# Expert outputs stored in eight planes by pick instead of accumulated in three sums, in an adaLN attention and mixture-of-experts layer

### Which function is being tuned?

```python
# B, S, H = 4, 256, 256; E, K, C, I = 64, 8, 128, 96
h = _layernorm(x) * (1 + ca) + sa
x = x + ga * attn(h, Wq, bq, Wk, bk, Wv, bv, Wo, bo)
h = (_layernorm(x) * (1 + cb) + sb).reshape(-1, H)
topw, topi = top_k(softmax(h @ router_weight.T), K)
topw = topw / sum(topw)
# pos = rank of the pick among all picks of its expert; dropped if pos >= C
xe = zeros(E, C, H).at[topi, pos].set(h)
g, u = split(xe @ gate_up_proj)
ye = (silu(g) * u) @ down_proj
y = sum over k of topw[k] * ye[topi[k], pos[k]]
x = x + gb * y
```

### What was edited?

- Each token row gets 64 more bytes: for each expert, an int8 count of the token's picks up to and including that expert, begun with its number of picks among the last 6 experts. VectorE makes it with a reduction and a scan over 64 experts per token tile. Token numbers become floats from -1024 up.
- The three sums become eight planes of 1024 x 256 floats. The place of an expert's output row is count x 1024 + (token - 1024), worked out by VectorE in one instruction per expert. Rows out of bounds are skipped. The stores are plain; none waits for another, and each ring buffer has its own semaphore.
- By the count, plane k is complete after expert 50 + k. Each plane (1 MB) is loaded then, plane 7 in four pieces.
- The experts that TensorE adds fall from 9 to 6; those stored rise from 55 to 58.
- GpSimd folds planes 0 to 2, the gate gb and the residual x; VectorE folds planes 3 to 6, the PSUM banks, GpSimd's part and plane 7.
- Eight planes are filled with zeros (8 MB) instead of three sums (3.4 MB), after the first expert weights instead of ahead of them.
- A slot buffer is loaded anew once the output of its expert is out (before: once its rows were transposed and its three columns copied). The last 8 experts have slot buffers of their own.

```diff
-    ROW = H + 4
-    NACC = 3
+    ROW = H + 4 + E // 4
-    NPICK = 9
+    NPICK = 6
     ADDED = E - NPICK
+    READY = ADDED - K
+    LATE = E - 8
-    sums = [nc.dram_tensor(f"sum{a}", [ACCROWS, H], FP32, kind="Internal").ap() for a in range(NACC)]
+    planes = nc.dram_tensor("planes", [K * TOK, H], FP32, kind="Internal").ap()
...
-            for a in range(NACC):
-                sp.dma_start(sums[a].rearrange("(n p) h -> p n h", p=P),
-                             zero_row[:, None, 0:H].broadcast_to([P, ACCROWS // P, H])).then_inc(s_fill, 16)
             for e0 in range(0, EARLY, GRP):
                 load_experts(e0, GRP, s_ew)
             load_experts(EARLY + ANYTIME, E - EARLY - ANYTIME, s_ew)
+            for k in range(K):
+                sp.dma_start(planes[k * TOK:(k + 1) * TOK, :].rearrange("(n p) h -> p n h", p=P),
+                             zero_row[:, None, 0:H].broadcast_to([P, TOK // P, H])).then_inc(s_fillp, 16)
...
                 if not first:
-                    sp.wait_ge(v_meta, e - GRP + 1)
-                    sp.wait_ge(p_xeT, e - GRP + 1)
-                sp.dma_start(xe[:, j, :], slot_rows.rearrange("(e c) r -> c e r", c=CAP)[:, e, :]).then_inc(xe_ld[j], 16)
+                    sp.wait_ge(v_ye, e - GRP + 1)
+                sp.dma_start(xe[:, j, :], slots_by_expert[:, e, :]).then_inc(xe_ld[j], 16)
...
-            for a in fold_order:
-                sp.wait_ge(added[a], 16 * adds_before(ADDED, a))
-                for b in range(B):
-                    sp.dma_start(part[:, a, b, :, :],
-                                 sums[a][b * S:(b + 1) * S, :].rearrange("(t p) h -> p t h", p=P)
-                                 ).then_inc(sum_ld[a][b], 16)
+            for e in range(READY - RING + 1, READY):
+                sp.wait_ge(moved[e % RING], 16 * uses(e))
+
+            for k in range(K):
+                e = READY + k
+                sp.wait_ge(moved[e % RING], 16 * uses(e))
+                plane = planes[k * TOK:(k + 1) * TOK, :].rearrange("(n p) h -> p n h", p=P)
+                if k < K - 1:
+                    sp.dma_start(part[:, k, :, :], plane).then_inc(plane_ld[k], 16)
+                else:
+                    for b in range(B):
+                        ts = slice(TPB * b, TPB * b + TPB)
+                        sp.dma_start(part[:, k, ts, :], plane[:, ts, :]).then_inc(last_ld[b], 16)
...
-            def add_expert(e):
-                a = sum_of(e)
+            pool.wait_ge(s_fillp, 16 * K)
+
+            def move_expert(e):
                 pool.wait_ge(v_ye, e + 1)
-                where = bass.IndirectOffsetOnAxis(ap=meta[:, 2, e:e + 1].bitcast(U32), axis=0)
-                if adds_before(e, a):
-                    pool.wait_ge(added[a], 16 * adds_before(e, a))
-                    pool.indirect_dma_start(sums[a], where, ye_ring[e % RING], None,
-                                            compute_op=ALU.add).then_inc(added[a], 16)
-                else:
-                    pool.indirect_dma_start(sums[a], where, ye_ring[e % RING], None).then_inc(added[a], 16)
+                pool.indirect_dma_start(planes, bass.IndirectOffsetOnAxis(ap=where[:, e:e + 1], axis=0),
+                                        ye_ring[e % RING], None, bounds_check=last_slot,
+                                        oob_is_err=False).then_inc(moved[e % RING], 16)
...
+            pool.wait_ge(plane_ld[0], 16)
+            pool.wait_ge(plane_ld[1], 16)
+            link(nc.gpsimd.tensor_tensor(part[:, 0, :, :], part[:, 0, :, :], part[:, 1, :, :], ALU.add))
+            pool.wait_ge(plane_ld[2], 16)
+            link(nc.gpsimd.tensor_tensor(part[:, 0, :, :], part[:, 0, :, :], part[:, 2, :, :], ALU.add))
+            for b in range(B):
+                ts = slice(TPB * b, TPB * b + TPB)
+                link(nc.gpsimd.tensor_tensor(part[:, 0, ts, :], part[:, 0, ts, :],
+                                             gbB[:, b:b + 1, :].broadcast_to([P, TPB, H]), ALU.mult))
+            nc.gpsimd.tensor_tensor(part[:, 0, :, :], part[:, 0, :, :], x_sb[:, :, :], ALU.add).then_inc(g_fold, 1)
...
+                link(V.tensor_reduce(own_picks[:, a], sel[:, a, ADDED:E], AX.X, ALU.add))
+                for t in ts:
+                    link(V.tensor_tensor_scan(rows_of(b)[:, t, H + 4:ROW].bitcast(I8), onesb[:, 0:E], sel[:, t, :],
+                                              own_picks[:, t:t + 1], ALU.mult, ALU.add))
...
-                if not last_:
-                    dve.wait_ge(xe_ld[j], 16 * (s // GRP) + 16)
-                    V.tensor_copy(meta[:, 0:3, s:s + 1],
-                                  xe[:, j, H:H + 3].rearrange("p (c o) -> p c o", o=1)).then_inc(v_meta, 1)
+                if s < ADDED:
+                    wait_rows_in(dve, s)
+                    got = rows_in(s)
+                    V.scalar_tensor_tensor(where[:, s:s + 1], got[:, H + 4:ROW].bitcast(I8)[:, s:s + 1], float(TOK),
+                                           got[:, H + 2:H + 3], ALU.mult, ALU.add).then_inc(v_where, 1)
...
                     if s - 3 >= RING:
-                        a = sum_of(s - 3 - RING)
-                        dve.wait_ge(added[a], 16 * adds_before(s - 3 - RING + 1, a))
+                        dve.wait_ge(moved[(s - 3) % RING], 16 * uses(s - 3 - RING))
...
+            dve.wait_ge(plane_ld[3], 16)
+            for k in range(4, K - 1):
+                link(fold(k))
             for b in range(B):
-                dve.wait_ge(sum_ld[whole][b], 16)
-                if b < 2:
-                    link(add_late(b))
-            for a in fold_order[1:-1]:
-                for b in range(B):
-                    link(add_sum(b, a))
+                ts = slice(TPB * b, TPB * b + TPB)
+                dve.wait_ge(p_late, b + 1)
+                link(V.tensor_tensor(part[:, 3, ts, :], part[:, 3, ts, :],
+                                     bank[b][:, :].rearrange("p (t h) -> p t h", t=TPB), ALU.add))
+                link(gated(3, b))
+            dve.wait_ge(g_fold, 1)
+            link(V.tensor_tensor(part[:, 3, :, :], part[:, 3, :, :], part[:, 0, :, :], ALU.add))
             for b in range(B):
-                link(add_sum(b, fold_order[-1]))
-                if b >= 2:
-                    link(add_late(b))
-                gated(b).then_inc(v_out, 1)
+                ts = slice(TPB * b, TPB * b + TPB)
+                dve.wait_ge(last_ld[b], 16)
+                link(gated(K - 1, b))
+                V.tensor_tensor(x_sb[:, ts, :], part[:, 3, ts, :], part[:, K - 1, ts, :], ALU.add).then_inc(v_out, 1)
```

More of the change, by code:

```diff
@@ L15, in adaln_moe_program @@
     FP32, BF16, FP16 = mybir.dt.float32, mybir.dt.bfloat16, mybir.dt.float16
-    I32, U32 = mybir.dt.int32, mybir.dt.uint32
+    I32, U32, I8 = mybir.dt.int32, mybir.dt.uint32, mybir.dt.int8
     ACT, ALU, AX = mybir.ActivationFunctionType, mybir.AluOpType, mybir.AxisListType
@@ L66, in adaln_moe_program @@
         ident = cst[:, 0:P]
-        tok = sb("tok", [P, B * TPB + 1], I32)
+        tok = sb("tok", [P, B * TPB + 1])
         router_sb = sb("router_sb", [P, HC, E])
@@ L74, in adaln_moe_program @@
         NXE = 8
-        stage = sb("stage", [P, NXE * (ROW + 5) + 2 * HC * CAP + 6 * I + 2 * CAP + 224 + 5 * H])
+        stage = sb("stage", [P, NXE * (ROW + 1) + 2 * HC * CAP + 6 * I + 2 * CAP + 64 + 5 * H])
         def region(whole, at, limit):
@@ L103, in adaln_moe_program @@
         gatew = ffn([NXE])
-        meta = ffn([4, E])
+        where = ffn([E], U32)
         ye_more = ffn([5, H])
@@ L182, in adaln_moe_program @@
         sum8 = sb("sum8", [P, TPB])
+        own_picks = sb("own_picks", [P, TPB])
         sel = early([TPB, E], BF16)
@@ L275, in adaln_moe_program @@
         xe_ld = [sem(f"slot_rows_loaded{j}") for j in range(NXE)]
-        v_meta = sem("meta_copied")
+        v_where = sem("places_ready")
+        late_ld = [sem(f"late_slot_rows_loaded{j}") for j in range(NXE)]
+        s_fillp = sem("planes_filled")
         p_xeT = sem("xeT_in_bank")
@@ L293, in adaln_moe_program @@
         p_late = sem("late_outputs_in_banks")
-        added = [sem(f"added{a}") for a in range(NACC)]
-        sum_ld = [[sem(f"sums_loaded{a}_{b}") for b in range(B)] for a in range(NACC)]
+        moved = [sem(f"moved_from_buffer{r}") for r in range(RING)]
+        plane_ld = [sem(f"plane_loaded{k}") for k in range(K - 1)]
+        last_ld = [sem(f"last_plane_loaded{b}") for b in range(B)]
+        g_fold = sem("gpsimd_folded")
         v_out = sem("out_ready")
@@ L300, in adaln_moe_program @@
         groups = [[par + 8 * half + 2 * i for i in range(4)] for par in range(2) for half in range(2)]
-        part = arena[:, 0:NACC * B * TPB * H].rearrange("p (a b t h) -> p a b t h", a=NACC, b=B, t=TPB)
-        late = region(arena, NACC * B * TPB * H, EARLY * EW)
+        part = arena[:, 0:K * B * TPB * H].rearrange("p (k n h) -> p k n h", k=K, h=H)
+        late = region(arena, K * B * TPB * H, 41 * EW)
+        xe_late = late([NXE, ROW])
```

(80 more changed lines are left out.)

7 lines of the change are left out of this document (3 added, 4 removed).

### What does the profiler show before the change?

How to read it: one execution, slowest core, us unless ns; L and a number is a source line. 1 busy time by engine, 2 the same in 40 slices (tenths; PEclk the granted TensorE clock), 3 DMA queues, 4 the chain that set the end, 5 groups by cost and what they waited for, 6 DMA issues and landing times.

```text
span 322.7 us, 7107 instructions
## 1 busy us (share of the span) xinstructions
PE 281.8 (87%) x2092; PEld 209.3 (65%) x2092; DVE 200.6 (62%) x619; ACT 159.0 (49%) x462; POOL 158.1 (49%) x156
## 2 busy tenths in 40 slices
PE   6999999899989899858656759899999999999990
PEld 3477577466746675646423349788888888778880
DVE  3396777778677957852332005667677678992186
ACT  3438198328743584443513015566666666692000
POOL 2710000004455354646677713788887688888200
PEclk9589999999999999798875978999999999999997
DMA  6980399999999998912499943799999989766972
GB/s 219 279 275 1 55 348 335 353 382 241 290 297 266 298 263 261 237 50 98 117 333 265 259 134 106 136 161 157 165 165 154 189 151 150 114 67 75 224 240 97
DMA packets 63496, 64.60 MB, mean 200 GB/s; under 512 B 4909, under 2 KB 60402, under 8 KB 63472
## 3 DMA queue, kind: packets, MB, share of 16 engines
q1 hardware_dynamic: 52768, 49.06, 55.1%
q0 software_dynamic: 10704, 15.24, 25.3%
HBM read 35.93 MB, written 28.84 MB: 201 GB/s over the span
## 4 chain that ended last, share of the span: by engine, by line
PE 60%; DVE 10%; issue 9%; ACT 7%; DMA 6%; another core or an unknown queue 5%; POOL 1%; SPq 1%; ACTq 0%; DVEq 0%
PE bank L1240 12%; PE bank L1254 7%; PE bank L916 6%; PE bank L1231 4%; PE bank L976 3%; PE bank L928 2%; PE bank L1022 2%; PE bank L1248 2%; PE bank L947 2%; PE bank L992 2%; PE bank L990 2%; DMA arena<-sum 2%; DVE arena L1616 2%; PE bank L944 2%
## 5 line engine op out<-in xcount | busy, mean ns | idle before, releaser
L584 POOL DMA_INDIRECT slot_rows<-stage x48 | 47.7, 994 | 39.3 <-issue 7.5
L1240 PE MATMUL bank<-arena,stage 128*128 (+1 forms) x256 | 55.2, 339 | 3.7 <-ACT stage L817 3.7
L1240 PEld LDWEIGHTS bank<-arena,stage 128*128 128x128 f32 x256 | 41.9, 197 | 4.9 <-ACT stage L817 4.0
L602 POOL DMA_INDIRECT sum<-kz,stage x26 | 40.2, 1545 | 8.8 <-issue 6.2
L1254 PE MATMUL bank<-arena,stage 96*128 (+1 forms) x128 | 40.3, 397 | 0.0
L817 ACT ACTIVATE stage<-bank 128x256 f32<-128x256 f32 x64 | 24.4, 383 | 28.7 <-remote 15.9
L1382 DVE TENSOR_REDUCE rmax<-bank 128x2 f32<-128x512 f32 (+1 forms) x48 | 30.6, 685 | 5.5 <-PE bank L947 5.0
L1574 DVE SCALAR_TENSOR_TENSOR stage<-stage,bank 128x96 f32<-128x96 f32 x64 | 16.2, 254 | 28.4 <-ACT stage L827 19.2
L571 POOL COPY stage<-slot_idx 128x16 uint32<-128x16 uint32 x2 | 0.4, 196 | 58.9 <-DVE slot_idx L1466 58.9
L602 POOL DMA_INDIRECT sum<-stage x17 | 26.3, 1546 | 6.0 <-issue 4.1
L916 PE MATMUL bank<-arena 128*128 128x512 f32 (+1 forms) x64 | 25.7, 526 | 2.9 <-ACT arena L632 2.9
(11 more groups left out here) (199 smaller groups left out, 606.3 us busy)
## 6 DMA issues: line engine op xcount, KB each, us to landing
slot_rows<-zero_row SPq DMA_DIRECT2D x8, 1040.0 KB, 12.6
stage<-slot_rows SPq DMA_DIRECT2D x64, 130.0 KB
arena<-in_gate_up SPq DMA_DIRECT2D x8, 768.0 KB
sum<-zero_row SPq DMA_DIRECT2D x3, 1152.0 KB, 12.6
arena<-in_down SPq DMA_DIRECT2D x4, 768.0 KB
arena<-sum SPq DMA_DIRECT2D x12, 256.0 KB, 5.6
arena<-in_gate_up SPq DMA_DIRECT2D x4, 672.0 KB
arena<-in_gate_up SPq DMA_DIRECT2D x2, 864.0 KB
```

What stands on the lines that cost most here:

```text
L584: pool.indirect_dma_start(slot_rows, bass.IndirectOffsetOnAxis(ap=idx[:, t, k:k + 1], axis=0), src[:, t, :], None, bounds_check=last_slot, ...
L602: pool.indirect_dma_start(sums[a], where, ye_ring[e % RING], None, compute_op=ALU.add).then_inc(added[a], 16)
L1240: last = mm(bank[2 + q % 2][:, 0:GU + 1], xeT[:, q % 2, k * CAP:(k + 1) * CAP], expert_w[:, s - 1, k * (GU + 1):(k + 1) * (GU + 1)], start ...
```

### How fast was the old version?

| what | value |
|---|---|
| median time | 326.18 us |
| profiled execution's own time | 324.52 us |
| its span in the profile | 322.7 us |
| PE busy | 281.8 us (87%) |
| VectorE (DVE) busy | 200.6 us (62%) |
| ScalarE (ACT) busy | 159.0 us (49%) |
| GpSimd (POOL) busy | 158.1 us (49%) |
| DMA | 64.60 MB, mean 200 GB/s |
| mean granted TensorE clock | 0.93 |
| share of PE in the chain that ended last | 60% |

### Did it help?

Slower: a run takes 9.1% more time than it did.

| | before | after |
|---|---|---|
| median | 326.68 us (10 runs, 322.08 to 328.07) | 359.32 us (10 runs, 351.92 to 361.18) |
| profiled execution's own time | 324.52 us | 355.32 us |
| span of that execution | 322.7 us | 353.4 us |

The ratio is 1.0905, 95% interval 1.0796 to 1.1015: the change makes the kernel 9% slower. The medians are 10% apart because they take in all runs, while every ratio here compares only the fast runs of two kernels that ran together (of the kernel after, those of 351.9 to 356.9 us). I had forecast 321.5 us.

What follows compares the result with a forecast made beforehand. The prediction took TensorE's late matmuls, then VectorE's tail and last store, to set the end. From a 322.7 us span, -1 - 7.9 + 4.6 + 0.5 = -3.8 us; with some chance of a better stage it forecast 321.5 us, range 316 to 328.

Steps and rivals of the forecast that it cites:

- The ring no longer holds TensorE: about 1 us less.: Expert stage near its end: with issues 0.96 us long, GpSimd's lag no longer makes TensorE wait for ring buffers; -1 us.
- some 17 us from 285 us: GpSimd's folds, overlapping the last experts: about 4 us per full plane, done by about 303 us.
- GpSimd and VectorE slow each other while both fold ... costs 7 us.: Rival, during the folds: mutual slowing costs 7 us, giving 330 us; no chance of its own (slower by over 1%: 0.16).
- The planes' loads, some 21 us from 276 us.: Beside the last experts: 8 MB of planes load in some 21 us, done by about 303 us.
- The shorter lead of the slot loads.: Rival, beside the plane loads: TensorE starves, costing 7 us, giving 330 us; no chance of its own.
- 72 late matmuls fewer: -7.9 us.: Late experts on TensorE: 72 matmuls fall away, 7.9 us less, so TensorE ends near 306 us.
- VectorE's tail: +4.6 us.: Behind TensorE at the end: VectorE's remaining steps and the store take 12.5 instead of 7.9 us, 4.6 us lost.
- Routing scans: +0.5 us.: Routing, ahead of the experts: the added scans cost perhaps 0.5 us of the chain.

### Why the change made it slower, and where the prediction failed

The change makes the kernel 9% slower (ratio 1.0905, 95% 1.0796 to 1.1015; 359.32 against 326.68 us) for two separate reasons.

**The main cause, some 16 us of the experts' stage:** once a store is issued in 0.98 us instead of 1.545 us, GpSimd issues its indirect DMAs 1.28 us apart whenever it can. After two or three of them TensorE's signals reach ScalarE mostly 1 to 2 us late, and since each expert's gate_up, tanh and down form a chain, each expert takes 1.85 us instead of 1.49. The old kernel was spared by its slow additions, 1.85 us apart. Shown from both sides: turning the additions into plain stores in the kernel before, nothing else (its sums are then left out), lengthened the step to 1.87 us and the kernel to 337.72 us (ratio 1.037), and made the way from the first gate_up to expert 56 16.0 us longer; in the kernel after, either additions again (1.85 us apart) or plain stores held 2.18 us apart by two small memsets brought the step back to 1.48 us and made that way 16 us shorter. Since the additions keep the DMA queues twice as busy (share 0.93 against 0.47), it isn't the load on them, and since the held-back stores were plain, it isn't their kind. The mean pace isn't the description: averaged over experts 16 to 48, issues came 1.76 to 2.03 us apart in the runs with late signals, and 1.86 us (additions again) and 1.93 us (the kernel before) apart where that stage had none, so what hurts is a row of close ones. What part of the chip holds the signals stays open.

**The second cause, 11 us before the late matmuls and about 14 in the total:** GpSimd's folds of whole planes, 4.5 us each, block VectorE's steps with two SBUF inputs for the last experts. A step on 128x1 elements took 4.57 us beside a fold and 0.15 us alone; TensorE stood behind it and ran at half clock (1.2 instead of 2.4 GHz) from 310.9 to 328.0 us. With the folds left out the kernel took 342.89 us, ratio 1.0465 instead of 1.0905, and this stretch was as long as before the change (16.2 us).

Point by point:

- *"The ring no longer holds TensorE: about 1 us less."* This is the step that failed. It took the 1.47 us of TensorE's own work as what an expert costs once GpSimd is fast. GpSimd did get fast as forecast (0.978 us), but the step rose to 1.85 us, and it took 104.0 us instead of 84.5 from the first gate_up to expert 56. The kernel before hinted at it: its only 2 late signals came right behind its only three plain stores, issued 1.58 and 1.42 us apart.
- *GpSimd's folds, "some 17 us from 285 us", beside the last experts.* The size was near (4.5 us per plane against 4 estimated, 19.2 in all), though by luck in part: one time of 441 ns for 128 elements doesn't tell which part of it grows with the size, and 16 times that is 7.1 us. The start was 305.03 us. That they run beside the experts' VectorE steps at no cost was the second step that failed.
- *"GpSimd and VectorE slow each other while both fold ... costs 7 us."* The right rival, but in the wrong place and too small: it was not VectorE's folds but its short steps for the last experts that were blocked, 11.4 us ahead of the late matmuls.
- *The planes' loads, some 21 us from 276 us.* They ran from 292.6 to 317.4 us, 24.8 us, and no fold of this kernel waited for them.
- *The shorter lead of the slot loads.* It did not starve TensorE: rows landed 2.5 to 4.7 us before use, and with additions again, where the lead was only 0.1 to 2.4 us, the step was 1.48 us with the same loads.
- *72 late matmuls fewer: -7.9 us.* Right mechanism, wrong size: -3.4 us, as the remaining 144 waited 1.89 us for a blocked VectorE step after the first six and ran at half clock until 328.0 us; undisturbed they took 16.55 us (312.40 to 328.95) in the run without folds, which is 7.2 less than before's 23.7.
- *VectorE's tail: +4.6 us.* It was +4.0 (11.9 against 7.9).
- *Routing scans: +0.5 us.* No visible cost; the first gate_up came 0.8 us earlier.
- Not in the forecast: the token row's load queued late, one expert step of 3.8 us. Moving the load earlier removed that wait, without a measurable gain in a kernel that still had the late signals and the folds.
- The design needs a fast GpSimd, and TensorE's signals need a slow one. With the step restored by slower issues, GpSimd was 20 to 32 us behind at expert 50, the planes completed late, and VectorE waited 20.27 us (additions, 347.18 us) or 32.53 us (memsets, 365.42 us) for them.

### What carries over to other kernels?

Ask of an engine made faster what it will now do in bursts and beside whom: a backlog on an engine off the critical path can be what spaces its work. Before moving elementwise work to GpSimd, list the VectorE instructions with two SBUF inputs that run beside it, however small, and put large GpSimd operations where none of them is on the chain, or cut them into pieces (beside GpSimd's four quarter-plane steps, 1.36 us each, a 128x1 step took 0.78 us; whether pieces would have saved time was not run). When every engine is less busy than before at an unchanged clock, compare the end of each producer with the start of its consumer, instruction by instruction: the waits' longest value (2.1 against 0.4 us) shows it sooner than their sum.

### What did the runs show of the hardware that I had not expected?

- Indirect DMAs issued by GpSimd for 128 rows each, 1.28 to 1.6 us apart, delay TensorE's signals, mostly by 1 to 2 us and by 2.5 us at most, around the third in a row, at 1.47 us apart around the fourth; at 1.85 and 2.18 us apart none of 52 was late in either run of the new kernel. The signals then come in a burst (four within 0.14 us once).
- The same issue costs GpSimd 0.96 to 0.98 us as a plain store and 1.55 us as an addition.
- A 128x2048 f32 addition took 4.5 us on GpSimd and 2.29 us on VectorE alone, and about 3.2 us on VectorE beside GpSimd's (three in 9.55 us).
- A VectorE addition of 128x1 elements took 4.57 us beside GpSimd's, 30 times its 0.15 us.
